# One core: the work of an attention batch is laid out anew over its eight head slots

## The diff under test

No work is added or dropped; the instructions change places, and the waits with them.

- Values: slots held 2, 2, 0, 2, 1, 1, 0, 0 of the eight products, and now 1, 2, 1, 1, 1, 2, 0, 0. The first is now at the end of slot 0 and belongs to a key block without a low part.
- Slot 7: TensorE's transposes of head 6 now come ahead of the next batch's key and query projections. VectorE takes the reciprocal of head 7's sums ahead of the keys.
- Router and second layer norm of the batch before: VectorE's moments move from slot 3 to the end of slot 2, the normalisation from slot 4 to 3; TensorE's transposes from 4 to 3, logits from 5 to 4; VectorE's choice of experts from slot 6 alone to 5 and 6.
- The next batch's input normalisation on VectorE moves from slot 5 to 4.
- GpSimd: the split of the next batch's first query moves behind head 7's normalisation; in slot 3 the two router steps come first.

```diff
@@ -65,7 +65,7 @@

-VW_ORDER = [(0, 0), (0, 2), (0, 1), (0, 3), (1, 0), (1, 2), (1, 1), (1, 3)]
+VW_ORDER = [(0, 2), (0, 0), (0, 1), (0, 3), (1, 0), (1, 2), (1, 1), (1, 3)]
 assert SPARE == QT * TOPK


@@ -440,25 +440,25 @@
             def body(b, last):
                 early = isinstance(b, int) and b < 2
                 for s in range(H):
+                    if s == 3 and not early:
+                        release(b - 2)
+                    if s == 3 and not (early and b == 0):
+                        rstds(b - 1, 1)
                     if s < H - 1:
                         query_parts(b, s + 1)
-                    elif not last:
-                        query_parts(b + 1, 0)
                     if not early and s < 3:
                         dispatch(b - 2, 3 * s, 3 * s + 2)
                     if early and b == 0 and s > 0:
                         split_expert(s - 1)
                     if early and b == 1 and s < 2:
                         split_expert(H - 1 + s)
-                    if s == 3 and not early:
-                        release(b - 2)
                     normalise(b, s)
                     if not early and s < 2:
                         dispatch(b - 2, 3 * s + 2, 3 * s + 3)
-                    if s == 2 and not last:
+                    if s == 3 and not last:
                         rstds(b + 1, 0)
-                    if s == 3 and not (early and b == 0):
-                        rstds(b - 1, 1)
+                    if s == H - 1 and not last:
+                        query_parts(b + 1, 0)

             pool.sem_inc(rows_free, 1)
             pool.memset(half[:, :], -0.5).then_inc(pool_pow, 1)
@@ -536,10 +536,8 @@
                     pe.wait_ge(dve_xn0, 1)
                 else:
                     pe.wait_ge(dve_xn, b + 1)
-                if not first:
-                    pe.wait_ge(dve_lg, b - 1)
-                elif b > 0:
-                    pe.wait_ge(act_vw, 8)
+                if not isinstance(b, int) or b > 0:
+                    pe.wait_ge(act_vw, 8 * b)
                 for t in range(QT):
                     if isinstance(b, int) and b == 0 and t > 0:
                         pe.wait_ge(*((dve_xn0, t + 1) if t < QT - 1 else (dve_xn, 1)))
@@ -570,14 +568,19 @@
                         pe.wait_ge(dve_wlo, 4)
                     else:
                         pe.wait_ge(dve_x2, b)
-                elif n == 7:
+                elif n == 5:
                     if first:
-                        pe.wait_ge(act_vw, 7)
+                        pe.wait_ge(dve_vw, 2)
                     else:
                         pe.wait_ge(act_xn2T, b)
+                elif n == 6:
+                    if first:
+                        pe.wait_ge(act_vw, 6)
+                    else:
+                        pe.wait_ge(dve_lg, b)
                 else:
-                    pe.wait_ge(*{1: (dve_vw, 2 * b + 1), 2: (act_vw, 8 * b + 2), 3: (act_vw, 8 * b + 3),
-                                 5: (dve_vw, 2 * b + 2), 6: (act_vw, 8 * b + 6)}[n])
+                    pe.wait_ge(*{1: (act_vw, 8 * b + 1), 2: (dve_vw, 2 * b + 1), 3: (act_vw, 8 * b + 3),
+                                 7: (act_vw, 8 * b + 7)}[n])
                 pairs(b_bank[:, :], cols(xnT, kt * 128, (kt + 1) * 128),
                       cols(wvo_sb, i * 512, (i + 1) * 512)).then_inc(pe_vw, 1)

@@ -638,7 +641,7 @@
                 if part == 0:
                     pe.wait_ge(dve_pTl, 8 * b + h + 1)
                     if h % 4 == 0:
-                        pe.wait_ge(act_vw, 8 * b + h + 4)
+                        pe.wait_ge(act_vw, 8 * b + (3 if h == 0 else 8))
                         pe.wait_ge(dve_vw, 2 * b + h // 4 + 1)
                     if h == 0:
                         if isinstance(b, int) and b == 0:
@@ -653,6 +656,8 @@
                     pe.matmul(o_bank[:, 128:T], vw13[:, 0, w], pT13[:, h % 2, 0:384], start=False, stop=False)
                 else:
                     w = slice(h * D, (h + 1) * D)
+                    if h == 0:
+                        pe.wait_ge(act_vw, 8 * b + 4)
                     pe.wait_ge(act_pT, 24 * b + 3 * h + 3)
                     pe.matmul(o_bank[:, 256:T], vw13[:, 1, w], pT13[:, h % 2, 384:640], start=False, stop=False)
                     pe.matmul(o_bank[:, 384:T], vw13[:, 2, w], pT13[:, h % 2, 640:768],
@@ -670,7 +675,7 @@
             def normed(b, in_body):
                 pe.wait_ge(dve_x2n, b + 1)
                 if in_body:
-                    pe.wait_ge(act_vw, 8 * (b + 1) + 7)
+                    pe.wait_ge(dve_vw, 2 * (b + 1) + 2)
                 for t in range(QT):
                     last = pe.transpose(r_bank(b)[:, t * 128:(t + 1) * 128], payload[:, t, 0, 0:D], ident)
                 last.then_inc(pe_xn2T, 1)
@@ -678,7 +683,7 @@
             def logits(b, in_body):
                 pe.wait_ge(act_xn2T, b + 1)
                 if in_body:
-                    pe.wait_ge(act_vw, 8 * (b + 1) + 8)
+                    pe.wait_ge(act_vw, 8 * (b + 1) + 6)
                 for t in range(QT):
                     last = pe.matmul(r_bank(b)[:, t * E:(t + 1) * E], xn2T[:, t * 128:(t + 1) * 128], wr_sb[:, :],
                                      start=True, stop=True)
@@ -720,14 +725,14 @@
                     has_one, has_two = s > 0 or not first, s > 1 or not first
                     for qt in range(QT):
                         scores(b, s, qt, odd)
-                    if s in (0, 1, 3, 4, 5):
-                        values(b, {0: 0, 1: 2, 3: 4, 4: 6, 5: 7}[s], first)
+                    if 0 < s < 6:
+                        values(b, {1: 1, 2: 3, 3: 4, 4: 5, 5: 6}[s], first)
+                    if has_one:
+                        transposes(*one, 0)
+                        transposes(*one, 1)
                     if s == H - 1 and not last:
                         project_k(b + 1)
                         queries(b + 1, 0)
-                    if has_one:
-                        transposes(*one, 0)
-                        transposes(*one, 1)
                     if has_two:
                         attend(*two, 0)
                     if s == H - 1 and not first:
@@ -736,16 +741,16 @@
                         transposes(*one, 2)
                     if has_two:
                         attend(*two, 1)
-                    if s in (0, 1, 3):
-                        values(b, {0: 1, 1: 3, 3: 5}[s], first)
+                    if s in (0, 1, 5):
+                        values(b, {0: 0, 1: 2, 5: 7}[s], first)
                     if s == 0 and first:
                         value_bias()
                     if not first:
                         if s == 2:
                             residual(b - 1, True)
+                        elif s == 3:
+                            normed(b - 1, True)
                         elif s == 4:
-                            normed(b - 1, True)
-                        elif s == 5:
                             logits(b - 1, True)
                     if s == H - 2 and not last:
                         project_x(b + 1, first)
@@ -938,19 +943,19 @@
                 for s in range(H):
                     one = (b, s - 1) if s else (b - 1, H - 1)
                     has_one = s > 0 or not first
-                    if s in (1, 2, 4):
-                        values(b, {1: 1, 2: 3, 4: 5}[s])
+                    if s in (1, 2, 6):
+                        values(b, {1: 0, 2: 2, 6: 7}[s])
                     if s == 2 and first:
                         value_bias()
-                    if s == 5 and not first:
+                    if s == 4 and not first:
                         normed(b - 1)
                     if s == H - 1 and not last:
                         project_x(b + 1)
                     exps(b, s, 0)
                     exps(b, s, 1)
                     exps(b, s, 2)
-                    if s in (0, 1, 3, 4, 5):
-                        values(b, {0: 0, 1: 2, 3: 4, 4: 6, 5: 7}[s])
+                    if 0 < s < 6:
+                        values(b, {1: 1, 2: 3, 3: 4, 4: 5, 5: 6}[s])
                     exps(b, s, 3)
                     if has_one:
                         evacuate(*one, 0)
@@ -1087,7 +1092,7 @@

             def values(b, n):

-                i, _ = VW_ORDER[n]
+                i = VW_ORDER[n][0]
                 half = slice(i * 512, (i + 1) * 512)
                 dve.wait_ge(act_vw, 8 * b + n + 1)
                 dve.tensor_tensor(vwl[:, half], b_bank[:, :], vwh[:, half].bitcast(F32), ALU.subtract).then_inc(dve_vw, 1)
@@ -1145,11 +1150,13 @@
             def b3(ap):
                 return ap.rearrange("p (t o) -> p t o", o=1).broadcast_to((128, QT, E))

+            def take_logits(b):
+                dve.wait_ge(pe_lg, b + 1)
+                dve.tensor_copy(lg[:, 0, :], r_bank(b)[:, 0:QT * E]).then_inc(dve_lg, 1)
+
             def choose(b, k):

                 if k == 0:
-                    dve.wait_ge(pe_lg, b + 1)
```

(25 more changed lines are left out.)

## The program it belongs to

```python
# 8 batches of 512 tokens, width 128, fp32
x = x + attention(layernorm(x))     # 8 heads of 128, causal; one K and one V head, shared by all heads
                                    # q = xWq + bq + pe, k = xWk + bk + pe, softmax(q k^T / sqrt(128)) v, then Wo
x = x + moe(layernorm(x))           # 9 experts 128 -> 352 -> 128, top 2 by router logits, silu(x Wg) * (x Wu) @ Wd
```

## The kernel as it stood

| | |
|---|---|
| time, median of 3 | 658.05 us (657.57 to 658.83) |
| the profiled execution | 658.56 us, its span 656.7 us |
| TensorE matmul busy (PE) | 600.8 us, 91% |
| VectorE (DVE) | 453.4 us, 69% |
| ScalarE (ACT) | 400.2 us, 61% |
| GpSimd (POOL) | 413.8 us, 63% |
| mean granted TensorE clock | 0.983 of full |
| a batch in steady state | 56.3 us |

### Profiler output for the unedited kernel

One profiled execution on the slowest core, in us unless ns is written; L12 is line 12 of the kernel. 1 busy time (PEld: TensorE's weight loads), 2 busy tenths in 40 slices (PEclk: granted clock), 3 DMA queues, 4 the chain that ended last, 5 costly groups with the idle time before them and its releaser, 6 DMA issues.

```text
span 656.7 us, 13818 instructions
## 1 busy us (share of the span) xinstructions
PE 600.8 (91%) x3787; PEld 520.1 (79%) x3788; DVE 453.4 (69%) x1432; ACT 400.2 (61%) x1095; POOL 413.8 (63%) x503
## 2 busy tenths in 40 slices
PE   8899899999989999998999999999998999999940
PEld 6688788778768877876787787788797999999940
DVE  5768676876867687686768768787578555655626
ACT  3777676677577667756766775767544444444420
POOL 4998964696478469647846974775555644435430
PEclk9999999999999999999999999999999999999985
DMA  9221400000000000000000000001013222222229
GB/s 271 77 68 45 121 1 1 10 26 1 2 22 13 0 9 25 0 2 22 13 0 9 25 0 1 21 24 24 28 55 102 74 60 62 59 60 60 66 90 321
DMA packets 34856, 30.74 MB, mean 47 GB/s; under 512 B 4880, under 2 KB 31216, under 8 KB 34800
## 3 DMA queue, kind: packets, MB, share of 16 engines
q1 hardware_dynamic: 30160, 20.51, 11.2%
q0 software_dynamic: 4352, 8.99, 4.1%
q10 hardware_dynamic: 288, 0.66, 0.3%
HBM read 17.93 MB, written 12.21 MB: 46 GB/s over the span
## 4 chain that ended last, share of the span: by engine, by line
PE 50%; POOL 21%; DVE 12%; issue 10%; DMA 3%; ACT 3%; POOLq 0%; SPq 0%; DVEq 0%; ACTq 0%
POOL xs_dram L407 9%; PE bank L524 8%; PE bank L528 7%; PE bank L525 7%; PE bank L632 6%; PE bank L827 6%; POOL pr L429 5%; PE bank L653 3%; PE bank L816 3%; POOL qT L422 2%; POOL qT L420 2%; PE bank L657 2%; DVE pr L1110 1%; DVE qT_in L1098 1%; PE bank L649 1%
## 5 line engine op out<-in xcount | busy, mean ns | idle before, releaser
L912 ACT ACTIVATE pr<-pr,nmax 128x128 f32<-128x128 f32 (+3 forms) x256 | 141.8, 555 | 100.9 <-DVE nmax L1110 100.3
L429 POOL TENSOR_TENSOR pr<-pr,rinv 128x128 f32<-128x128 f32 (+2 forms) x192 | 115.4, 631 | 44.6 <-DVE rinv L1117 44.1
L499 POOL DMA_INDIRECT y_dram<-pr,wgu_in x72 | 69.1, 960 | 76.4 <-ACT pr L1005 71.4
L1110 DVE CUSTOM_DVE_ANT_0 pr<-bank,cst 128x128 f32<-128x128 f32 (+3 forms) x256 | 114.0, 487 | 4.1 <-PE bank L528 1.0
L632 PEld LDWEIGHTS bank<-cst,pr 128*128 128x128 f32 x640 | 75.5, 141 | 41.6 <-POOL pr L429 12.7
L632 PE MATMUL bank<-cst,pr 128*128 128x128 f32 x640 | 91.7, 275 | 10.3 <-POOL pr L429 7.7
L1098 DVE SCALAR_TENSOR_TENSOR qT_in<-bank,bq_sb,pe_sb 128x512 f32<-128x512 f32 x64 | 47.9, 749 | 61.5 <-PE bank L528 54.7
L422 POOL TENSOR_TENSOR qT<-qT_in,qT 128x512 fp32r<-128x512 f32 x64 | 82.1, 1283 | 5.2
L420 POOL CAST qT<-qT_in 128x512 fp32r<-128x512 f32 x64 | 39.8, 621 | 71.1 <-DVE qT_in L1098 70.2
L407 POOL DMA_INDIRECT xs_dram<-payload,slot x64 | 63.8, 997 | 17.7 <-issue 15.0
L1005 ACT ACTIVATE pr<-bank,wgu_in 128x128 f32<-128x128 f32 x72 | 26.5, 368 | 77.2 <-PE bank L827 77.2
(11 more groups left out here) (177 smaller groups left out, 1488.8 us busy)
## 6 DMA issues: line engine op xcount, KB each, us to landing
wgu_in<-xs_dram SPq DMA_DIRECT2D x72, 65.0 KB, 1.9
x_all<-L_attn_x SPq DMA_DIRECT2D x8, 256.0 KB, 5.4
out<-x_all SPq DMA_DIRECT2D x8, 256.0 KB, 6.0
wgu_in<-L_ffn_Wg SPq DMA_DIRECT2D x9, 176.0 KB, 2.3
wgu_in<-L_ffn_Wu SPq DMA_DIRECT2D x9, 176.0 KB, 2.6
wd_sb<-L_ffn_Wd SPq DMA_DIRECT2D x2, 576.0 KB, 6.3
y_dram<-pr,wgu_in POOLq DMA_INDIRECT x72
xs_dram<-payload,slot POOLq DMA_INDIRECT x64, 2.3
```

The lines of the kernel that those rows point to most:

```text
L429: pool.tensor_tensor(p, p, rinv[:, h % 2, qt:qt + 1].broadcast_to((128, (qt + 1) * 128)), ALU.mult).then_inc(pool_pn, 1)
L499: pool.indirect_dma_start(y_dram[:, :], bass.IndirectOffsetOnAxis(ap=xs[:, i, D:D + 1].bitcast(I32), axis=0), ys[:, i, :], None).then_inc( ...
L912: act.activation(p, p, ACT.Exp, bias=nmax[:, h % 2, qt:qt + 1], scale=-1.0, accum_out=rsum[:, h % 2, qt:qt + 1]).then_inc(act_p, 1)
L1110: dve.tensor_tensor_reduce(out=pr[:, h % 2, PR[qt]:PR[qt + 1]], in0=s_bank[qt], in1=cst[:, C_MASK + T - w:C_MASK + T], scale=-SCALE, scala ...
```

## Forecast, written ahead of the run

The prediction took TensorE to bound the loop of batches, but not alone. Its terms, 10 us lost less 4 and 2 gained, made some 4 us slower, taken as 3: 661 us, range 651 to 667 us.

## On the chip

Slower: a run takes 1.2% more time than it did.

| | before | changed |
|---|---|---|
| time, median of 4 | 658.44 us (657.57 to 659.39) | 666.19 us (665.27 to 666.96) |
| ratio | | 1.012, 95% interval 1.0101 to 1.014 |
| span of the profiled execution | 656.7 us | 664.1 us |
| TensorE matmul busy | 600.8 us | 600.3 us |

The account below looks back on a forecast made before the run.

Parts of the forecast that it names:

- The new wait: Slot 3: TensorE idles 1.4 us at its transposes of the router's normalised rows, near 10 us in seven batches.
- VectorE's chain of moments: Slot 3: moments, 1.8 us, precede head 3's query and masks, which end near 262.4 instead of 260.6 us.
- The input's wait: Slot 7: TensorE's 0.7 us idle for the next input's low part fills with transposes, six times, gaining 4 us.
- The start of batch 1: Start of batch 1: TensorE's 1.7 us wait for GpSimd goes, gaining some 2 us.
- The waits for GpSimd that stay: Slots 0 to 3: GpSimd works without pause, so slot 0's gain, 0.3 us included, becomes a longer wait there.
- The forecast's other side: Slot 3: VectorE and ScalarE catch up, new wait a few tenths, about 651 us; chance of faster 0.34.

## Review

### Why the prediction was right on the direction, and short on the size

**Main cause.** The change lets TensorE ask for the router's normalised rows one slot earlier, before VectorE has them. In a steady batch TensorE idles 1.84 us at the end of slot 3, 12.4 us over seven batches; the kernel went from 658.44 to 666.19 us. With those transposes exchanged for a value product, so that they come in slot 4, the time was 656.51 us, 9.7 us less, and the wait was 0.40 us. So all the rest of the change together gains some 2 us against the kernel before.

**The new wait** was forecast at 1.4 us in seven batches, 10 us: the step was right, and its size short. It measured 1.84 in the steady batches, 1.5 in batch 1 and 1.7 in the last. What was mis-sized is VectorE's chain of moments: taken as 1.79 us from the trace before, it took 264.70 - 262.17 = 2.53 us, because its last step, 4 elements wide, lasted 1.19 us beside GpSimd's normalisation and ended with it. Counted from the start of VectorE's residual, the rows were forecast done after 7.95 us and came after 8.5; TensorE was forecast there after 6.55 us and came after 6.8.

**Why the rows are late.** The prediction laid all of it on VectorE's moments of the rows, which now stand ahead of head 3's masks. With the moments put back behind the masks, the wait was still 1.39 of 1.84 us. So in the two orders that ran, most of the wait belongs to the move as such: moments, GpSimd's power, the values' low part and 1.4 us of normalisation did not fit between the residual at the end of slot 2 and TensorE's end of slot 3.

**The input's wait, 4 us of gain.** Before, TensorE waited in slot 7 for the low part of the next batch's input; the forecast was that transposes fill this time. In the changed kernel the wait went, six times, 0.66 to 0.83 us. This seems to need another of its moves too, which the prediction did not name and no run tried alone: the choice of experts is spread over slots 5 and 6. With slot 7's part of the change alone in the kernel before (transposes ahead of the next keys, GpSimd's split of the next query last), VectorE made both choices ahead of head 6's reciprocal, TensorE waited 0.44 us for head 6's weights in the same place, 0.39 us more of a steady batch went to VectorE's placing of rows beside that split, and the kernel took 1.002 times as long as before.

**The start of batch 1, 2 us of gain**, failed. The wait of 1.7 us for GpSimd went, but batch 1 began with 1.05 us for the split of its first query, now behind an expert's weights and the normalisation; measured from slot 7 to slot 7 it was 0.09 us longer. In the changed kernel that order is still better than the old one: with the split put back ahead of head 7's normalisation, batch 1 grew by 3.2 us and the kernel took 671.26 us. Batch 0 lost 0.9 us, of which nothing was forecast. Around slots 0 and 1 it had a wait of 1.40 us for the values' low part, and has one of 1.77 us for GpSimd's split of head 1's query, which TensorE reaches earlier with one value product fewer in slot 0; no run took batch 0 apart.

**The waits for GpSimd that stay.** The forecast was that GpSimd, which works without a pause in slots 0 to 3, sets their time, so that what TensorE gains there becomes a longer wait. This held best. From head 1's query on VectorE to TensorE's transposes in slot 3, batch 4 took 21.95 to 21.99 us in the kernel before, in the changed one and in all five variants; batch 7 alone moved, from 23.12 to 22.02. So the 8.6 us in nine waits for the query's split look like a second cause, but in steady batches they lie in slack: with GpSimd's split put back ahead of head 7's normalisation, the wait in batch 4 fell from 0.75 to 0.45 us, and that kernel was 5 us slower.

**The sum of a steady batch**: +1.84 for the rows, -0.67 for the input, +0.10 for VectorE's placing; 1.27 us, against 57.41 - 56.17 = 1.24 measured. "Placing" is VectorE's work on the rows' places ahead of head 1's query. Over the kernel the forecast's terms were 10 for the rows, 4 and 2 off, so 4, taken as 3. Measured they are 12.4 for the rows, 4.4 off for the input, 0.6 off at the start of batch 1 (1.68 less 1.05), and 0.9 more for batch 0: 8.3 us, where the batches grew by 8.0 and the time by 7.75. That these agree so well is in part luck: the placing added 1.1 us over batches 2 to 7, and slots 0 to 3 of batch 7 gave back 1.1, neither of them forecast nor tried apart. The rows' term and the start of batch 1 are the two that were mis-sized most. The forecast's other side, 651 us with a new wait of a few tenths, has its condition in the kernel with the transposes exchanged for a value product: a wait of 0.40 us in slot 3, but 656.51 us. There batches 2 to 7 gained 1.5 us against the kernel before, where the forecast has some 3.6 for the input, and batches 0 and 1 lost 0.6 together, where it has 2.8 of gain. The measured 666.19 us lie 0.8 us inside the upper end of the range, 667 us, and the loss is over twice the 3 us that were forecast: the direction and the mechanism were foreseen, the size was not.

### What to carry to other kernels

Before a consumer is moved a slot earlier, lay its producer's whole chain over the engines from the last event that cannot move, and compare its end with the consumer's arrival: this one took 8.5 us against about 6.8. A wait on the busiest engine that lies inside a stretch which another engine paces costs nothing; find such stretches by marks that keep their distance when the waits inside them change (here 21.95 to 21.99 us in seven kernels). Idle time that fills with moved work moves the next wait of the same chain into view, so the moves of a bundle are to be costed together.

### What the runs showed of the hardware

- VectorE's short steps can grow while GpSimd works on a tensor in SBUF. Here `den` and `veps` are small steps of VectorE on SBUF alone, the first in placing rows, the second the last of the moments. The `den` step, 4 elements wide, had a median of 0.20 us before and of 1.04 us in the changed kernel, where it starts during GpSimd's split (1.26 us and more). The `veps` step took 1.19 us and ended at 264.79 us, GpSimd's normalisation at 264.75. VectorE's masks and queries, which read PSUM, kept their times beside the same work. It is not a wait each time: before the change `den` began beside GpSimd's normalisation and took 0.20 us, and there GpSimd's three tiles took 2.21 instead of 1.76 us. Then a later step, `wrow`, grew instead, from 0.16 to 0.68 us, and ended at 238.28, GpSimd at 238.26, so that from TensorE's transposes in slot 7 to head 1's query it took nearly the same in both kernels, 4.02 and 4.12 us. The Trainium skill, GPSIMD Engine Reference, section "1. Specifications", says that the SBUF interfaces are shared with VectorE, with contention for its instructions in a two-port mode or with two SBUF inputs. The trace agrees where there are two SBUF inputs: the key's low part (L1085 before, L1090 changed) took 0.69 us the one time it ran alone and 1.1 to 1.7 beside GpSimd, while steps with one SBUF input, the batch-norm statistics (0.87 us) and the reciprocals (0.17 to 0.18 us), kept their times. `den` and `veps` have one SBUF tensor as input and grew all the same; whether they run in a two-port mode the profile does not show. The cause is read from these times; no run took the overlap alone away.
- VectorE stands still for about 3 us (2.84 to 3.03) each time its loop begins again, in both kernels, with no wait that the profile shows. The changed kernel:

```profile
185.42 0.75 DVE L1103 SCALAR_TENSOR_TENSOR qT_in<-bank,bq_sb,pe_sb 128x512 f32<-128x512 f32 x1 [3.03 <-issue]
```

  The loop holds two batches, and before the change batches 3 and 5, which begin with this pause, took 59.2 us where 4 and 6 took 56.2. The cause was not tried.
